# A raw store in three pieces and a last stage with the projection folded into the attention state

**Trace summary.** How to read it: one execution, slowest core, us unless ns; L and a number is a source line. 1 busy time by engine, 2 the same in 40 slices (tenths; PEclk the granted TensorE clock), 3 DMA queues, 4 the chain that set the end, 5 groups by cost and what they waited for, 6 DMA issues and landing times. The chain is left out here.

```text
span 1498.7 us, 40713 instructions
## 1 busy us (share of the span) xinstructions
PE 1386.4 (93%) x14071; PEld 1276.6 (85%) x14071; DVE 1240.9 (83%) x2480; ACT 953.0 (64%) x1671; POOL 488.1 (33%) x375
## 2 busy tenths in 40 slices
PE   5999998999977999999999999999999899999998
PEld 4788887878767999888999988899998799999997
DVE  4777777877767999999999999999997666767665
ACT  3666665666655668666766866676684466666664
POOL 3343433443331111110011111011110477777775
PEclk8999999999988999999999999999999899999999
DMA  5557576676749866677866667776662454555552
GB/s 131 174 169 226 178 222 192 198 218 184 225 136 271 200 154 166 173 193 193 195 167 162 160 175 193 194 184 174 162 163 62 150 162 157 166 156 159 163 157 73
DMA packets 265759, 259.80 MB, mean 173 GB/s; under 512 B 13440, under 2 KB 226688, under 8 KB 259584
## 3 DMA queue, kind: packets, MB, share of 16 engines
q1 hardware_dynamic: 265728, 259.40, 63.3%
HBM read 158.69 MB, written 100.66 MB: 173 GB/s over the span
## 5 line engine op out<-in xcount | busy, mean ns | idle before, releaser
L725 PE MATMUL ps_dw<-raw_hi,hankel_hi 128*128 128x256 f32 x1152 | 348.1, 302 | 23.7 <-DVE raw_lo L890 9.9
L727 PE MATMUL ps_dw<-raw_hi,hankel_lo 128*128 128x256 f32 x1152 | 332.1, 288 | 0.0
L726 PE MATMUL ps_dw<-raw_lo,hankel_hi 128*128 128x256 f32 x1152 | 331.7, 288 | 0.0
L725 PEld LDWEIGHTS ps_dw<-raw_hi,hankel_hi 128*128 128x128 f32 x1152 | 220.9, 192 | 33.2 <-issue 33.2
L890 DVE TENSOR_TENSOR raw_lo<-raw_stage,raw_hi 128x256 fp32r<-128x256 f32 x384 | 233.1, 650 | 13.0 <-ACT raw_hi L828 8.2
L828 ACT CAST raw_hi<-raw_stage 128x512 fp32r<-128x512 f32 x192 | 228.5, 1190 | 10.3 <-DMA raw_stage<-raw_qkv 10.3
L726 PEld LDWEIGHTS ps_dw<-raw_lo,hankel_hi 128*128 128x128 f32 x1152 | 220.9, 192 | 0.0
L727 PEld LDWEIGHTS ps_dw<-raw_hi,hankel_lo 128*128 128x128 f32 x1152 | 220.4, 191 | 0.0
L886 DVE TENSOR_TENSOR hankel_lo<-hankel,hankel_hi 128x768 fp32r<-128x768 f32 x192 | 185.2, 965 | 8.1 <-ACT hankel_hi L823 8.0
L1172 POOL TENSOR_TENSOR att_t_lo<-att_t,att_t_hi 128x1024 fp32r<-128x1024 f32 x64 | 151.6, 2369 | 87.7 <-ACT att_t_hi L1145 87.7
L823 ACT CAST hankel_hi<-hankel 128x768 fp32r<-128x768 f32 x192 | 161.3, 841 | 4.8 <-DVE dw_v L960 3.8
(11 more groups left out here) (146 smaller groups left out, 3389.6 us busy)
## 6 DMA issues: line engine op xcount, KB each, us to landing
raw_stage<-raw_qkv SPq DMA_DIRECT2D x48, 1024.0 KB, 8.9
raw_qkv<-raw_stage SPq DMA_DIRECT2D x15, 3072.0 KB, 12.7
hankel<-in_taps SPq DMA_DIRECT2D x96, 292.0 KB, 5.9
hankel<-in_taps SPq DMA_DIRECT2D x96, 290.0 KB, 6.6
x_in<-in_x SPq DMA_DIRECT2D x64, 256.0 KB, 3.7
x_steps<-x SPq DMA_DIRECT2D x64, 256.0 KB, 2.2
q_aggregated<-raw_stage SPq DMA_DIRECT2D x256, 64.0 KB, 2.0
raw_stage<-q_aggregated SPq DMA_DIRECT2D x64, 256.0 KB, 3.4
```

The costliest lines, as they stand in the source:

```text
L725: pe.matmul(out, hankel_hi[k][:, c, at], raw_hi[k][:, c, :, tiles], start=m == 0, stop=False)
L726: pe.matmul(out, hankel_hi[k][:, c, at], raw_lo[k][:, c, :, tiles], start=False, stop=False)
L727: mm = pe.matmul(out, hankel_lo[k][:, c, at], raw_hi[k][:, c, :, tiles], start=False, stop=m == 2)
```

**Old kernel.**

| what | value |
|---|---|
| time, three runs | 1499.99, 1502.47, 1504.12 us |
| profiled execution: its time, its span | 1500.59 us, 1498.7 us |
| granted TensorE clock, mean | 0.983 of full speed |
| PE, DVE, ACT, POOL busy, whole span | 1386.4, 1240.9, 953.0, 488.1 us |
| 60 to 440 us (phase A): PE, DVE, ACT busy | 349.52, 291.33, 231.41 of 380 us |
| 1200 to 1300 us (phase C): PE, DVE, ACT, POOL busy | 100.00, 69.58, 63.13, 73.92 of 100 us |
| the same stretch: DMA busy share, GB/s | 0.53, 161 |
| 1200 to 1400 us: steps (reciprocals of L1210) | 41 |
| 1200 to 1400 us: addition of L1206 | 292 ns each |
| 1200 to 1400 us: POOL subtraction over 512 elements, L1163 | 1.30 us each |
| phase C: first vector instruction, end of span | 1165.91 us, 1498.7 us |
| projection store raw_qkv<-raw_stage, 3072 KB, issue to landing | 12.7 us |

**Reference program.**

```python
qkv = einsum('oc,bchw->bohw', w_qkv, x)                 # 384 channels
dw  = depthwise 5x5 convolution of qkv
agg = grouped 1x1 (48 groups of 8) of dw
ms  = concatenate([qkv, agg], axis=1)                   # 32 heads of (q, k, v), 8 channels each
q, k = relu(q), relu(k);  v = [v, 1]
kv  = einsum('bhnd,bhne->bhde', k, v)                   # 8 x 9 per head: the state
out = einsum('bhnd,bhde->bhne', q, kv)
out = out[..., :-1] / (out[..., -1:] + ATT_EPS)         # numerator / denominator
p   = einsum('oc,bchw->bohw', w_proj, att)              # 256 -> 128 channels
return x + p * inv + (bn_beta - bn_mean * inv)
```

**Modification.** The store of a set's projection, one DMA of 3 MB before, becomes three DMAs of 1 MB, issued in slots 2, 3 and 0, for the q, k and v groups in turn. The semaphore counts follow.

Phase C is rewritten. Ahead of its steps, each batch's state is transposed and multiplied by the projection's weights, so that one 128x128 matrix by batch and half of the heads takes q straight to the output. The 32 denominators of a token come from a product with a 32-column matrix; they are laid out with heads on partitions. Their inverses are spread to the 128 channels by a product with a 0/1 matrix over 32 rows, two steps later; q is multiplied by these, split into two halves, and projected. The q of the step is one plain float32 product in place of three float32r ones. The order of steps is by band of tokens, with the 8 batches inside.

```diff
+                if j == 0 and past(it, 2):
+                    store_raw(sp, keep, raw_dram, it - 2, 2 * HEADS, 3 * HEADS, raw_stored)
+                if j == 3 and past(it, 1) and within(it, SETS):
+                    store_raw(sp, keep, raw_dram, it - 1, HEADS, 2 * HEADS, raw_stored)
                 if j == 2 and past(it, 1):
...
-                        store_raw(sp, keep, raw_dram, it - 1, 0, GROUPS, raw_stored)
+                        store_raw(sp, keep, raw_dram, it - 1, 0, HEADS, raw_stored)
...
# phase C, PE, one slot
-                    pe.matmul(ps_q[:], keep["wqkv_hi"][:, 0:C], x1_hi[:, jq % 2, :], start=True, stop=False)
-                    pe.matmul(ps_q[:], keep["wqkv_lo"][:, 0:C], x1_hi[:, jq % 2, :], start=False, stop=False)
-                    pe.matmul(ps_q[:], keep["wqkv_hi"][:, 0:C], x1_lo[:, jq % 2, :], start=False, stop=True).then_inc(q_mm, 1)
...
-                    for t in range(STEP_TILES):
-                        for s in range(2):
-                            q = (q2[jn] if s else q1[:, jn % 2, :])[:, t * P:(t + 1) * P]
-                            mm = pe.matmul(ps_n[:, t, s * NUM:(s + 1) * NUM], q, nums[:, s, bass.ds(bn_ * NUM, NUM)],
-                                           start=True, stop=True)
...
-                            mm = pe.transpose(ps_t[s][:, t, :], att[:, jt % 2, t, s, :], ident)
+                if within(rb, BANDS):
+                    pe.wait_ge(inv_done, n - SPREAD + 1)
+                    if past(n, SPREAD + 1):
+                        pe.wait_ge(qs_done, 2 * (n - SPREAD))
+                    for s in range(2):
+                        for t in range(STEP_TILES):
+                            rows = slice(t * QUADRANT, (t + 1) * QUADRANT)
+                            at = s * P
+                            mm = pe.matmul(ps_b[:, t, at:at + P], keep["consts"][rows, SELECT + s * C:SELECT + (s + 1) * C],
+                                           den_inv[rows, jb % 2, :], start=True, stop=True)
+                    mm.then_inc(bc_mm, 1)
+                if within(rp, BANDS):
+                    if past(n, LAST + 2):
+                        pe.wait_ge(result_done, n - LAST - 1)
+                    for s in range(2):
+                        pe.wait_ge(qs_lo_done, 2 * (n - LAST) + s + 1)
+                        hi, lo = qs_hi[:, jp % 4, s, :], qs_lo[:, jp % 4, s, :]
+                        pe.matmul(ps_p[jp % 2][:], fused_hi[:, s, jp, :], hi, start=s == 0, stop=False)
+                        pe.matmul(ps_p[jp % 2][:], fused_lo[:, s, jp, :], hi, start=False, stop=False)
+                        mm = pe.matmul(ps_p[jp % 2][:], fused_hi[:, s, jp, :], lo, start=False, stop=s == 1)
+                    mm.then_inc(p_mm, 1)
+                if within(r, BANDS):
+                    pe.wait_ge(x1_loaded[j], 16 * (r + 1))
+                    if past(n, 1):
+                        pe.wait_ge(q_out, n)
+                    pe.matmul(ps_q[:], keep["wq1"][:], x1[j], start=True, stop=True).then_inc(q_mm, 1)
+                if within(rd, BANDS):
+                    pe.wait_ge(q_out, n)
+                    pe.wait_ge(q2_loaded[jd], 16 * (rd + 1))
+                    if past(n, 2):
+                        pe.wait_ge(den_done, n - 1)
+                    for s in range(2):
+                        for t in range(STEP_TILES):
+                            q = (q2[jd] if s else q1[:, jd % 4, :])[:, t * P:(t + 1) * P]
+                            mm = pe.matmul(ps_d[t * QUADRANT:(t + 1) * QUADRANT, 0, :], dsel[:, s, jd, :], q,
+                                           start=s == 0, stop=s == 1)
+                    mm.then_inc(den_mm, 1)
...
# phase C, PE, once ahead of the steps
+            for s in range(2):
+                pe.wait_ge(state_ready, s + 1)
+                for b in range(B):
+                    mm = pe.transpose(turn[s][b // 4][:, b % 4, :], state[:, s, b, :], ident)
...
+                    mm = pe.matmul(turn[s][b // 4][:, b % 4, :], state_t[:, s, b, :], keep["wproj_t"][:, s * C:(s + 1) * C],
+                                   start=True, stop=True)
...
# phase C, DVE, one slot
+                    for s in range(2):
...
+                        dve.tensor_tensor(qs[:, jb % 2, s, :].rearrange("p (t i) -> p t i", i=P),
+                                          q.rearrange("p (t i) -> p t i", i=P), ps_b[:, :, at:at + P], ALU.mult).then_inc(qs_done, 1)
...
-                    for t in range(STEP_TILES):
-                        dve.tensor_tensor(att[:, jn % 2, t].rearrange("p s (h e) -> p s h e", e=D),
-                                          src[:, t, :, 0:C].rearrange("p s (h e) -> p s h e", e=D),
-                                          spread(den_inv[:, t], 3, D), ALU.mult).then_inc(att_done, 1)
+                    dve.tensor_scalar(den[:], ps_d[:, 0, :], ATT_EPS, None, ALU.add).then_inc(den_done, 1)
...
+                    dve.reciprocal(den_inv[:, jd % 2, :], den[:]).then_inc(inv_done, 1)
# phase C, ACT, one slot: two casts of 512 elements and the relu; POOL: two subtractions of 512
+                        act.copy(qs_hi[:, jb % 4, s, :], qs[:, jb % 2, s, :]).then_inc(qs_hi_done, 1)
+                        pool.tensor_tensor(qs_lo[:, jb % 4, s, :], qs[:, jb % 2, s, :], qs_hi[:, jb % 4, s, :].bitcast(F32),
+                                           ALU.subtract).then_inc(qs_lo_done, 1)
```

More of the change, by code:

```diff
@@ L73 @@
 QUADMASK = BATCHROW + B
-CONSTS = QUADMASK + QUADS
+SELECT = QUADMASK + QUADS
+CONSTS = SELECT + 2 * C
 BQ, BV, WP, GAMMA, BETA, MEAN, VAR = range(7)
@@ L307, in _ @@
                 load_taps(sp, args, keep, 0, s)
-            for j in range(UNROLL):
-                slot(0, j)
-            with sp.Fori(1, SETS - 1) as it:
+            for it in range(2):
+                for j in range(UNROLL):
+                    slot(it, j)
+            with sp.Fori(2, SETS - 1) as it:
                 for j in range(UNROLL):
@@ L607, in phase_b @@
         raw_stored = keep["raw_stored"]
[L609 removed]
+        ALL_STORED = 16 * KINDS * SETS
         taps_loaded = keep["taps_loaded"]
@@ L974, in phase_c @@
 def phase_c(nc, args, keep, x1_dram, qa_dram, out):
-    UNROLL = BATCH_STEPS
+    UNROLL = B
+    BANDS = BATCH_STEPS
     LAST = 5
+    SPREAD = 3
     with ExitStack() as ctx:
@@ L991, in phase_c @@
         q2 = [spare[:, UNROLL - AHEAD + j, :] for j in range(UNROLL)]
-        x1_hi, x1_lo = sb("x1_in_hi", [P, 2, STEP], F32R), sb("x1_in_lo", [P, 2, STEP], F32R)
-        q1 = sb("q1", [P, 2, STEP])
+        q1 = sb("q1", [P, 4, STEP])
         ksum = sb("ksum", [P, 2, B])
[L995 to L999, removed]
+        state = sb("kv_state", [P, 2, B, C])
+        state_t = sb("kv_state_t", [P, 2, B, C])
+        dsel = sb("ksum_by_head", [P, 2, B, 2 * HEADS])
+        fused_hi, fused_lo = sb("fused_hi", [P, 2, B, C], F32R), sb("fused_lo", [P, 2, B, C], F32R)
+        den, den_inv = sb("den", [P, P]), sb("den_inv", [P, 2, P])
+        qs = sb("q_scaled", [P, 2, 2, STEP])
+        qs_hi, qs_lo = sb("q_scaled_hi", [P, 4, 2, STEP], F32R), sb("q_scaled_lo", [P, 4, 2, STEP], F32R)
         result = sb("result", [P, 4, STEP])
@@ L1002, in phase_c @@
         ps_q = bank("ps_q", [P, STEP])
-        ps_n = bank("ps_n", [P, STEP_TILES, 512])
-        ps_t = [bank(f"ps_t{s}", [P, STEP_TILES, P]) for s in range(2)]
-        ps_p = bank("ps_p", [P, STEP])
+        ps_d = bank("ps_d", [P, 4, P])
+        ps_b = bank("ps_b", [P, STEP_TILES, 512])
+        ps_p = [bank(f"ps_p{i}", [P, STEP]) for i in range(2)]
         x1_loaded = keep["x1_loaded"]
@@ L1016, in phase_c, with load @@
         block = ctx.enter_context(nc.Block())
+        turn = [[ps_q[:].rearrange("p (b c) -> p b c", c=C), ps_d[:]],
+                [ps_p[i][:].rearrange("p (b c) -> p b c", c=C) for i in range(2)]]
         @block.sync
         def _(sp):
[L1020 to L1023, removed]
+            def load(r, j):
+                if past(r, 1) or j >= AHEAD:
+                    load_x1(sp, keep, x1_dram, BANDS * j + r, x1[j], x1_loaded[j])
@@ L1024, in load @@
                 sp.dma_start(q2[j].rearrange("p (t i) -> p t i", i=P),
[L1025 to L1030, removed]
+                             qa_dram[bass.ds((BANDS * j + r) * STEP_TILES, STEP_TILES), :, :].rearrange("t c i -> c t i")).then_inc(q2_loaded[j], 16)
@@ L1032, in slot @@
+            def slot(r, j):
+                n = UNROLL * r + j
+                rd, jd = back(r, j, LAST, UNROLL)
+                if within(rd, BANDS):
                     sp.wait_ge(result_done, n - LAST + 1)
-                    sp.dma_start(out[bass.ds(bd, 1), :, jd * STEP:(jd + 1) * STEP].rearrange("a c t -> (a c) t"),
+                    sp.dma_start(out[jd:jd + 1, :, bass.ds(rd * STEP, STEP)].rearrange("a c t -> (a c) t"),
                                  result[:, jd % 4, :]).then_inc(stored[jd % 4], 16)
-                    if within(bd + 1, B):
-                        load(bd + 1, jd)
+                    if within(rd + 1, BANDS):
```

(181 more changed lines are left out.)

73 lines of the change are left out of this document (22 added, 51 removed).

**Predicted.** TensorE was taken to set the pace in phases A and C: 1502.5 - 20 (store) - 69 (steps) + 9 (folding) = 1422 us, and 1420 with a little won in filling and draining; range 1392 to 1452 us.

**Effect.** New time over old: 0.9343, so faster.

The changed kernel takes 1402.97 us (median of 4 runs, 1400.98 to 1404.49) against 1501.23 us beside it: ratio 0.9343, 95% interval 0.9322 to 0.9364, so 98 us less. A second comparison gave 1403.11 against 1494.39 us, ratio 0.9389 (0.9373 to 0.9404). The changed kernel's median repeats within 0.2 us; that of the kernel before is up to 9 us lower in the later comparisons (1492.33 and 1494.39 us). The profiled execution took 1403.78 us, its span is 1402.0 us.

What follows compares the result with a forecast made beforehand.

Steps and rivals of the forecast that it cites:

- That TensorE sets the pace in the last stage: Phase C: TensorE was taken as busy all of 200 us for 41 steps and still pacing after the change.
- That products on quarters of the array work side by side: Phase C's two new product groups: 0.7 us each; if not side by side, 3.6 us together and about 1557 us total.
- The 69 us saved in the 64 steps: Phase C: each step falls from 4.88 to 3.8 us, so 64 times 1.08 is 69 us saved.
- The step before: Phase C step of the old kernel: 4.88 us, from 41 steps in 200 us.
- The step after: Phase C step of the changed kernel: taken as 3.8 us, since TensorE's and VectorE's sums lie close together.
- TensorE's terms: Phase C step: six float32r products 1.4 us, one plain float32 product 0.95, two new groups 0.7 each; sum 3.75 us.
- the two quarter-array groups: Phase C step: two groups of 16 records of 128 columns on parts of the array, 0.7 us each.
- the six projections: Phase C step: six float32r products stay, at 0.23 us start to start, 1.4 us.
- VectorE's sum: Phase C step: three passes over 512 elements at 0.75, a reciprocal at 0.95, an addition at 0.29: 3.5 us.
- Filling and draining: A little won in filling and draining takes the forecast from 1422 to 1420 us.
- Folding the projection into the state: Ahead of phase C's steps: transposes, products, copies and subtractions chained across engines while TensorE has nothing else, about 9 us cost.
- The store, 20 us: Phase A: the next x waits behind the 3 MB store; behind 1 MB it should come in time, 20 us saved.

**Why the prediction held, and which terms were off.**

The forecast was 1420 us, in a range of 1392 to 1452 us; measured were 1403 us. The main cause of the gain is the last stage: TensorE is busy without a gap there both before and after, and its work in one of the 64 steps fell from 4.93 to 3.68 us, which saves 80 us. The work put ahead of the steps costs 11 us of that, a better start and end give 8 back, and the stage is 77 us shorter. Most of the rest of the 98 us is the store, 18 us in the traces. With the new last stage alone, and the store as it was, the kernel took 1417.4 against 1492.3 us.

Point by point:

- **That TensorE sets the pace in the last stage, and goes on doing so: right.** Making one group of its products 1.14 us longer, with the same values out, made the kernel 74 us longer, which is 64 times that.
- **That products on quarters of the array work side by side: right.** It was read from products of phase A on 64x64 parts and carried over to parts of 32 rows and of 32 columns, and the result rests on it. The spreading of the inverses over 32-row parts takes 0.66 us a step; over the full height the same 16 records take 1.80 us. The Trainium skill, TensorEngine Tiling (Array Packing), section Theoretical Speedup, says up to 4 times for a dimension of 32 or less. The trace agrees with the direction and shows 2.7 times: four records do start together, every 0.11 us, but the first and the last of the four bunches take 0.21 and 0.22 us.
- **The 69 us saved in the 64 steps: mis-sized, 80 measured, the largest miss.** The step before was put at 4.88 us, from 41 reciprocals in 200 us; from one to the next it is 4.93 us, and that is 3 us over 64 steps. The step after was put at 3.8 us and is 3.68, which is the other 8 us. TensorE's terms summed to 3.75 us: the two quarter-array groups cost 0.58 and 0.66 us where 0.7 each was put down, the six projections 1.49 us where it was 1.4. The 0.05 us added because VectorE's sum, 3.5 us, lay close was not needed: its two passes that multiply q take 0.63 and 0.68 us and not 0.75, which makes 3.3 us, and since instructions overlap it was busy 3.05 us a step.
- **Filling and draining, 2 us won: too low by 6 us.** From the first q product to the end the last stage took 331.0 us before and 243.3 us after, 87.7 us less, of which 80 are the 64 steps. So about 8 us came from the ends. Some 4 of them are waits: from the first q product on TensorE waited 6.3 us before and 2.8 us after. The other 4 are clock, which the forecast left out. Before, the first steps fell into the stretch in which TensorE was granted the lower of its two clock levels, 1.2 GHz (0.50 of full speed from 1170 to 1175 us, after TensorE had waited for VectorE at the end of phase B); the 144-column products started 0.48 us apart there and 0.24 us later on. After, the folding lies in that stretch (0.50 from 1150 to 1154 us), and the first steps have 2.4 GHz. TensorE worked 8.1 us of the steps at the lower level before and none after; at the higher one that work takes half as long, an estimated 4.1 us less. So part of the folding's 10.8 us is the price of the lower clock, which the steps paid before the change.
- **Folding the projection into the state, 9 us: about right.** The first q product starts 12.8 us after the first product of the stage, before 2.0 us: 10.8 us.
- **The store, 20 us: right in the mechanism, in size between 12 and 18 us.** In the traces phase A ends 18.0 us earlier and the x load is never waited for. Timed, the store alone gave 12 us (8 to 16), and beside the new last stage 14 us (1403.1 against 1417.4, from two comparisons). The runs of the kernel before beside these were 7 to 9 us shorter than in the first comparison. They have no trace, so where those us lie stays open; their mean granted clock was 0.985 to 0.989, against 0.983 in the traced run, in which three of the stalls behind the store were followed by some 3 us at half the clock. The forecast said that x waits behind the store. More exactly, the x load leaves late, since SyncE was held 5.67 us at the DMA issue ahead of it, and then takes about 5 us to land where 3 us is the median in the changed kernel. Three pieces of 1 MB issued together brought nothing (1417.0 us, as with one of 3 MB); only spread over three slots are they worth their place.
- **What the prediction did not price: the lag of two steps.** It took TensorE's and VectorE's sums as if they overlapped freely. They do so only because the inverses are used two steps behind the denominators. With the inverses used one step behind, TensorE waits 1.48 us a step for the inverse and VectorE 1.02 us for the spreading, and the kernel took 1503.9 us, no faster than before the change.

**What to carry to other kernels.**

Where one engine is busy without a gap, price a rewrite by that engine's records in one step, and products on quarters of the array by rows of such products. Read the length of a step from one start to the next, over many steps, and not from a count in a window. Then look at each loop of two engines: here, with the second engine's answer used one step later, the round trip of 1.48 us was paid in every step, and one more step of lag removed it. Look also at what a large store does to the DMAs issued behind it in the same queue: here 3 MB held the next issue for 5 to 7 us. Spreading it over the slots removed that, and splitting it alone changed nothing.

**What the runs showed of the hardware.**

A DMA issue that usually takes 0.34 us took 5.67 us, at longest 6.9 us, when it came 4 us behind 3 MB of 512-byte rows handed to the same queue; with 1 MB pieces one or two slots apart no x1 store took over 0.35 us. Three pieces of 1 MB handed over together took 5.89 us themselves, and the next DMA 3.58 us.

Records of 128 columns cost 1.80 us for 16 on the whole array, 0.66 us on 32-row parts and 0.58 us on 32-column parts. On the 32-row parts four records start within 0.02 us, and the next four 0.11 us later.

The granted clock fell from 1.00 to 0.50 behind three of the 14 stalls of TensorE in phase A (1.6, 1.9 and 2.1 us long) and not behind others of up to 2.0 us. The same work without these stalls kept 1.00 from 60 to 413 us.

A plain float32 product over 512 columns takes 0.95 us, and a float32r product of the same shape 0.23 us.
